# One decoder layer on eight cores: self attention with its transposes and value products interleaved, and the last FFN unit handled in halves

## The chip, the cores and the metric

The program runs on all 8 cores of one Trainium2 chip, in two dies of four. Each core takes 4 of the 32 batch rows and the cores do not talk to each other. The time is device microseconds (us) of the slowest core for one execution.

## The reference

For each batch row, x is 56 x 128 and the context 1500 x 96, all in fp32. Three steps follow each other, each with a residual sum and a layer norm:

```python
q, k, v = x @ Wq, x @ Wk, x @ Wv            # 16 heads of 8, 4 groups of keys and values
p = softmax(where(causal, q @ k.T * 8**-0.5, -inf))
x = layernorm(x + (p @ v) @ Wp.T + bp)      # self attention
q, k, v = x @ Wq, ctx @ Wk, ctx @ Wv        # 8 heads of 64
x = layernorm(x + softmax(q @ k.T / 8) @ v @ Wo + bo)   # cross attention
w = top 2 of softmax(x @ gate_w), normalised            # 8 experts and one shared
y = sum_e w[e] * (silu(x @ w_gate[e]) * (x @ w_up[e])) @ w_down[e] + shared(x)
x = layernorm(x + y)
```

## The kernel before, in words

A core's 4 batch rows are handled as two pairs p = 0 and 1 of 112 tokens. One list, `SCHEDULE` (lines 67 to 163), written by hand, names every stage as an item such as `("S4", 0, 2)`. Each engine walks the same list and executes those items for which it has a function, strictly in that order: PE (TensorE), ACT (ScalarE), DVE (VectorE), POOL (GpSimd), and SP, which issues the loads. Semaphores tie the engines together. So where an item stands in the list sets what is queued in front of it on every engine that takes part in it.

Self attention of a pair goes through these items:

- `fill` (line 713): bf16 products on zeros that nobody reads, which keep PE at work; with a second argument above 0 they wait for `vo_set`, the mark that `vo_out` (ACT, line 790) has emptied the bank they overwrite.
- `S0k`, `S0q`: keys, values and queries. ACT and DVE split each into a high and a low part (`k_low`, `q_low` on DVE).
- `S1` j = 0 to 3: scores (a mask product and a score product, 448 columns each); DVE takes the row maxima of each (line 897). The results alternate between two PSUM banks, so `S1` j+2 waits for the maxima of `S1` j.
- `S2`: four transposes of the maxima (line 499), which DVE adds to the queries (line 903).
- `S3` g = 0 to 3: transposed scores; ACT takes the exponential of each (line 752). Two banks alternate here as well.
- `S4` g = 0 to 3 (line 517): probabilities times values, one product for each group. Each uses 32 columns of the array and its own 32 rows of one bank. ACT copies the bank to `m_pl` once.
- `O`, `S5`, `S6`, `stats1`, `x1`, `S7`, `S8`: division, projection, residual sum (`x_rows`, made on POOL by `residual`, line 1099), layer norm, transposition and the queries of cross attention (`xq_hi`, `xq_lo`).

`prod_qk` and `prod_vo` (lines 601 and 612) multiply the cross-attention weight matrices with each other, in quarters; they wait for the loads `x_wqk` and `x_wvo`. `qk_out` and `vo_out` copy the results out. `max` items (PE line 622, DVE line 946) then find the maxima of the cross-attention scores: twelve of them, with other items put between them by the table `between` (lines 89 to 92). After them come the main loop over the context and the FFN.

The FFN has 18 units, 9 for each pair. Unit j is `gu` (gate and up products), `hid` (ACT silu, then DVE multiplication to 112 x 256), `turn` (two PE transposes into one bank), `split` (ACT high part, DVE low part) and `down` (PE). The last unit, j = 17, is followed by the last sum, the layer norm and the store.

The items concerned stand like this before the change:

```python
    add(("fill", 9, 0), ("S0k", 0), ..., ("S1", 0, 0), ("S1", 0, 1), ("prod_qk", 0), ("S1", 0, 2), ("S1", 0, 3),
        ("ct", 0, 0), ("prod_qk", 1), ("qk_out", 0), ("S2", 0), ("k_low", 1), ("q_low", 1), ("prod_qk", 2), ("ct", 0, 1))
    groups("S3", 0, 0, 1, 2, 3)
    add(("S1", 1, 0))
    groups("S4", 0, 0, 1, 2, 3)
    add(("prod_qk", 3), ("qk_out", 1), ("O", 0), ...
```

Of the kernel before, what the change touches and what calls it, by code (L numbers as in the profile page):

```python
# [6 lines left out]
ALU = mybir.AluOpType  # L7
# [42 lines left out]
UNITS = len(EXPERTS)  # L50
HW = 2 * PT
# [9 lines left out]
def schedule():  # L61
# [17 lines left out]
    add(("fill", 9, 0), ("S0k", 0), ("k_low", 0), ("masks", 0), ("S0q", 0), ("q_low", 0), ("masks", 1), ("S0k", 1),  # L79
        ("S0q", 1), ("S1", 0, 0), ("S1", 0, 1), ("prod_qk", 0), ("S1", 0, 2), ("S1", 0, 3), ("ct", 0, 0), ("prod_qk", 1),  # L80
        ("qk_out", 0), ("S2", 0), ("k_low", 1), ("q_low", 1), ("prod_qk", 2), ("ct", 0, 1))
    groups("S3", 0, 0, 1, 2, 3)
    add(("S1", 1, 0))
    groups("S4", 0, 0, 1, 2, 3)
    add(("prod_qk", 3), ("qk_out", 1), ("O", 0), ("ct", 0, 2), ("S1", 1, 1), ("S5", 0), ("S1", 1, 2), ("S6", 0),
        ("stats1", 0), ("S1", 1, 3), ("prod_vo", 0), ("prod_vo", 1), ("vo_out", 0), ("x1", 0), ("S2", 1), ("S7", 0),
        ("v", 0, 0), ("S8", 0, 0), ("S3", 1, 0), ("max", 0, 0), ("max", 0, 1), ("S8", 0, 1), ("w", 0))

    between = {3: [("S3", 1, 1), ("xq_lo", 0, 0)], 4: [("v", 0, 1), ("S3", 1, 2)],
# [96 lines left out]
def bass_decoder_layer(nc, x_t, x_n, ctx_n, ctx_t, s_w, s_wp_t, s_bias, x_wqk, x_wvo, gate_w, w_all, consts, out):  # L186
    with ExitStack() as ctx:
# [3 lines left out]
        def bits(ap):  # L191
            return ap.bitcast(F32)
# [131 lines left out]
        def wait(eng, s, n):  # L324

            if n > 0:
                eng.wait_ge(s, n)

        def bank_of(item):

            lane, k = turn(item)
            if item[0] == "Y" and item[2]:
                return ((ps_a[0], ps_a[1]), (ps_u, ps_b[1][:, 0, :]))[item[1]][item[2] - 1]
            if SCHEDULE.index(item) >= PROLOGUE:
                return side_ps
            return ((side_ps, ps_u), (ps_b[1][:, 0, :], ps_b[1][:, 1, :]))[lane][k % 2]
# [114 lines left out]
        def _(pe):  # L451
# [240 lines left out]
            def down(item, j):
# [7 lines left out]
                for half, w in enumerate(down_weights(j)):  # L700
                    rows = slice(half * PT, (half + 1) * PT)
# [18 lines left out]
            stages = {"S0q": S0q, "S0k": S0k, "S1": S1, "S2": S2, "S3": S3, "S4": S4, "O": O, "S5": S5, "S6": S6, "S7": S7,  # L720
# [9 lines left out]
        def _(act):  # L730
            act_f = nc.scalar.activation

            def copy(dst, src):
                return act_f(dst, src, ACT.Copy)  # L734
# [135 lines left out]
        def _(dve):  # L870
# [155 lines left out]
            def hid(item, j):  # L1026

                p, e = j // UNITS, EXPERTS[j % UNITS]
                dst, up = ring(hid_s, j, HID_RING, ED)[0:PT, :], gu_banks[j % 2][:, ED:2 * ED]
                silu = ring(silu_s, j, SILU_RING, ED)[0:PT, :]  # L1030
                dve.wait_ge(silu_set, j + 1)
                wait(dve, turned, j - HID_RING + 1)
                if e == EX:
                    ins = tt(dst, up, silu, ALU.mult)
                else:
                    dve.wait_ge(gate_set, p + 1)
                    ins = stt(dst, up, wt[p][:, e:e + 1], silu, ALU.mult, ALU.mult)  # L1037
                ins.then_inc(hid_set, 1)
# [34 lines left out]
        def _(pool):  # L1073
# [59 lines left out]
            stages = {"S0k": residual, "stats1": norm_of, "stats2": norm_of, "out": norm_of, "x1": x1, "ct": split_ct,  # L1133
# [76 lines left out]
```

## Time and profile before

| | |
|---|---|
| median of 3 runs | 154.28 us (154.26 to 155.99) |
| the profiled execution | 153.48 us; span of its slowest core 151.7 us |
| spans of the cores | 150.8 to 151.7 us |
| PE busy | 134.6 us, 89% of the span |
| DVE, ACT, POOL busy | 106.4, 91.2 and 68.7 us |

The span runs from the first to the last instruction of a core; 1.78 us of the profiled execution lie outside it. A timeline row gives the start and the length in us, the engine, the source line, the operation, what it writes and reads, how often (a row can merge neighbours), and in brackets how long the engine had been idle and what ended that. PE is the product, PEld the load of its stationary operand. The end of a product is modelled, so that the distance between starts says more than its length.

### The profile page before, as it was taken

To read this page: it belongs to the slowest core of one execution; us is meant where nothing else is said; L and a number is where in the kernel's file an instruction comes from. 1 tells how busy PE (TensorE), PEld (TensorE's weight loads), DVE (VectorE), ACT (ScalarE), POOL (GpSimd) and SP (SyncE) were. 2 spreads that over 40 slices of the span, in tenths; PEclk is the share of its full clock that TensorE was granted. 3 is DMA by queue.
4 is the path that set the end of the run, shared out by engine and by line. 5 is a ranking of instruction groups with operands and counts; after the bars stand their busy time and mean duration, and the time that the engine had idled before them with its cause. 6 is when DMAs were issued, how large, how long until landed. Compare 5 with 4: busy or idle time off the path is not lost.

```text
span 151.7 us, 2216 instructions; the slowest of 8 cores (150.8 to 151.7 us)
## 1 busy us (share of the span) xinstructions
PE 134.6 (89%) x735; PEld 103.3 (68%) x735; DVE 106.4 (70%) x222; ACT 91.2 (60%) x164; POOL 68.7 (45%) x74
## 2 busy tenths in 40 slices
PE   6968987997979969988999999998999979999960
PEld 2845555644758858766778688896887858768850
DVE  0357372979498764899878986597477696798652
ACT  3644625754696759794967958759559424443420
POOL 8911644469499666445639485243520011301001
PEclk9999999999999999999999999999999999999995
DMA  6799962033842513104250002100000000000000
GB/s 137 149 221 161 171 180 87 0 105 112 217 136 55 154 51 104 51 0 117 97 150 0 0 0 89 67 0 0 0 0 0 0 4 2 2 0 6 13 0 15
DMA packets 4675, 10.07 MB, mean 66 GB/s; under 512 B 660, under 2 KB 2884, under 8 KB 4664
## 3 DMA queue, kind: packets, MB, share of 16 engines
q1 hardware_dynamic: 4520, 9.78, 26.5%
q10 hardware_dynamic: 144, 0.15, 0.4%
q8 instruction: 6, 0.10, 0.3%
q14 instruction: 5, 0.04, 0.1%
HBM read 9.81 MB, written 0.11 MB: 65 GB/s over the span
## 4 chain that ended last, share of the span: by engine, by line
PE 55%; DVE 26%; DMA 6%; POOL 4%; issue 4%; ACT 3%; SPq 1%; POOLq 0%; DVEq 0%
DVE mx L946 7%; PE ps_a L622 6%; DVE p_lo L954 6%; DMA p_whole<-in_x_wqk 6%; PE ps_u L658 5%; PE ps_u L659 5%; PE ps_u L660 5%; PE ps_b L643 4%; PE ps_b L644 4%; PE ps_b L645 4%; DVE r_ln L971 3%; PE ps_a L676 2%; PE ps_a L678 2%; PE ps_b L708 2%; PE ps_a L677 2%
## 5 line engine op out<-in xcount | busy, mean ns | idle before, releaser
L946 DVE TENSOR_REDUCE mx<-ps_a 112x1 f32<-112x500 f32 x48 | 31.2, 672 | 9.4 <-PE ps_a L622 9.1
L954 DVE TENSOR_TENSOR p_lo<-p_whole,p_hi 125x896 fp32r<-125x896 f32 x24 | 31.4, 1313 | 5.5 <-ACT p_whole L833 5.5
L831 ACT ACTIVATE p_hi<-ps_b 125x896 fp32r<-125x896 f32 x24 | 22.1, 920 | 17.7 <-PE ps_b L645 17.6
L833 ACT ACTIVATE p_whole<-ps_b 125x896 f32<-125x896 f32 x24 | 21.9, 914 | 0.0
L622 PE MATMUL ps_a<-ct_hi,xq_hi 96*112 96x500 f32 x48 | 19.3, 422 | 2.6 <-DVE mx L946 2.2
L1117 POOL TENSOR_TENSOR v_lo<-v_raw,v_hi 125x384 fp32r<-125x384 f32 x12 | 13.2, 1102 | 13.8 <-ACT v_hi L734 13.8
L658 PE MATMUL ps_u<-p_hi,v_hi 125*97 125x448 f32 x48 | 18.3, 380 | 0.7 <-DVE p_lo L954 0.7
L1111 POOL TENSOR_TENSOR ct_lo<-ct_raw,ct_hi 96x500 fp32r<-96x500 f32 x12 | 16.7, 1398 | 3.7 <-ACT ct_hi L734 3.7
L643 PE MATMUL ps_b<-xq_hi,ct_hi 97*125 97x448 f32 x48 | 18.0, 375 | 0.3 <-ACT p_whole L833 0.3
L1091 POOL TENSOR_TENSOR rstd<-mv,eps 112x1 f32<-112x1 f32 x6 | 2.7, 458 | 33.0 <-DVE mv L922 33.0
L644 PE MATMUL ps_b<-xq_lo,ct_hi 96*125 96x448 f32 x48 | 17.7, 368 | 0.0
L660 PE MATMUL ps_u<-p_hi,v_lo 125*96 125x448 f32 x48 | 17.6, 366 | 0.0
L659 PE MATMUL ps_u<-p_lo,v_hi 125*97 125x448 f32 x48 | 17.6, 366 | 0.0
L645 PE MATMUL ps_b<-xq_hi,ct_lo 96*125 96x448 f32 x48 | 17.5, 365 | 0.0
L1123 POOL TENSOR_TENSOR gu_lo<-w_raw,gu_hi 128x768 fp32r<-128x768 f32 x6 | 12.0, 1994 | 10.4 <-ACT gu_hi L734 10.4
L846 ACT ACTIVATE p_s<-ps_a 112x256 f32<-112x256 f32 x18 | 6.9, 385 | 12.9 <-PE ps_a L678 12.8
L622 PEld LDWEIGHTS ps_a<-ct_hi,xq_hi 96*112 96x112 f32 x48 | 8.3, 174 | 7.0 <-issue 5.7
L1123 POOL TENSOR_TENSOR wd_hl<-w_raw,wd_hl 128x768 fp32r<-128x768 f32 x3 | 7.9, 2633 | 7.6 <-ACT wd_hl L734 7.6
L1037 DVE SCALAR_TENSOR_TENSOR ct_raw<-ps_a,wt,p_s 112x256 f32<-112x256 f32 x16 | 7.7, 482 | 4.2 <-ACT p_s L846 3.9
L643 PEld LDWEIGHTS ps_b<-xq_hi,ct_hi 97*125 97x125 f32 x48 | 8.9, 186 | 2.6 <-issue 0.7
L644 PEld LDWEIGHTS ps_b<-xq_lo,ct_hi 96*125 96x125 f32 x48 | 9.0, 188 | 0.9
L645 PEld LDWEIGHTS ps_b<-xq_hi,ct_lo 96*125 96x125 f32 x48 | 9.0, 188 | 0.9
(224 smaller groups left out, 287.2 us busy)
## 6 DMA issues: line engine op xcount, KB each, us to landing
w_raw<-in_w_all SPq DMA_DIRECT2D x9, 384.0 KB, 3.4
ct_raw<-in_ctx_t SPq DMA_DIRECT2D x12, 187.5 KB, 6.5
v_raw<-in_ctx_n SPq DMA_DIRECT2D x4, 562.5 KB
p_whole<-in_x_wqk SPq DMA_DIRECT2D x1, 448.0 KB, 8.4
p_whole<-in_x_wvo SPq DMA_DIRECT2D x1, 448.0 KB, 12.0
cst<-in_consts SPq DMA_DIRECT2D x1, 180.0 KB, 3.6
sw<-in_s_w ACTq DMA_DIRECT2D x1, 145.5 KB, 3.2
xt<-in_x_t SPq DMA_DIRECT2D x1, 112.0 KB, 3.4
```

The lines of the kernel that those rows point to most:

```text
L622: mm(ps_a[k % 2][0:PT, 0:CHUNK], xq_hi[0:CX, n, r * PT:(r + 1) * PT], ct_hi[0:CX, s, chunk * CHUNK:(chunk + 1) * CHUNK], start=True, stop= ...
L643: mm(dst, ct_hi[:, s, keys], xq_hi[:, n, :], start=True, stop=False)
L644: mm(dst, ct_hi[0:CX, s, keys], xq_lo[:, n, :], start=False, stop=False)
L645: ins = mm(dst, ct_lo[:, s, keys], xq_hi[0:CX, n, :], start=False, stop=True)
L658: mm(ps_u[0:CX + 1, 0:XR], v_hi[0:KT, s, t, :], hi, start=(t == 0), stop=False, skip_group_check=True)
L659: mm(ps_u[0:CX + 1, 0:XR], v_hi[0:KT, s, t, :], lo, start=False, stop=False, skip_group_check=True)
L660: ins = mm(ps_u[0:CX, 0:XR], v_lo[0:KT, s, t, :], hi, start=False, stop=(t == NT - 1), skip_group_check=True)
L831: act_f(p_hi[use % 3][0:KT, :, :], src, ACT.Exp, scale=X_SCALE)
L833: act_f(p_raw[use % 2][0:KT, :, :], src, ACT.Exp, scale=X_SCALE).then_inc(exp_raw, 1)
L946: reduce(mx[:, r, chunk:chunk + 1], ps_a[k % 2][0:PT, 0:CHUNK], AX.X, ALU.max).then_inc(a_max, 1)
L954: tt(p_lo[use % 3][0:KT, :, :], p_raw[use % 2][0:KT, :, :], bits(p_hi[use % 3][0:KT, :, :]), ALU.subtract).then_inc(plo_set, 1)
L1123: ptt(lo, w_source(i), bits(hi), ALU.subtract).then_inc(w_pool, 1)
```

## The change

- The list of the prologue: 6 fills in place of 9 at the start. `prod_qk` leaves its places between the `S1` items: quarter 0 goes behind `S2`, quarter 1 behind `S4`, quarters 2 and 3 behind the last `S1` of pair 1. `prod_vo` quarters 0 and 1 go behind `S7` and `S8`, and `vo_out` 0 behind the second half of `S8`.
- Three of the four transposes of `S2` for pair 0 become items `T` of their own between the `S1` items, with two single fills; their bank is now `ps_a[1]`. A third single fill goes in front of `S7`.
- `S4` of pair 0 is interleaved with `S3`: 0 behind `S3` 2, 1 behind `S3` 3, 2 and 3 behind `S1` of pair 1.
- `S3` 0 of pair 1 moves from in front of the first `max` to behind the third, in front of a fill.
- `residual` on POOL moves from the place of `S0k` to that of `O`.
- The last FFN unit: multiplication, transposes, high and low parts are made in two halves of 128 (then 112) columns; the two transposes go to two banks, so the unit waits for the low part of the unit before it. In `hid` the wait for silu comes last.

```diff
-    add(("fill", 9, 0), ("S0k", 0), ... 
-        ("S0q", 1), ("S1", 0, 0), ("S1", 0, 1), ("prod_qk", 0), ("S1", 0, 2), ("S1", 0, 3), ("ct", 0, 0), ("prod_qk", 1),
...
+    add(("fill", 6, 0), ("S0k", 0), ("k_low", 0), ("masks", 0), ("S0q", 0), ("q_low", 0), ("masks", 1), ("S0k", 1),
+        ("S0q", 1), ("S1", 0, 0), ("S1", 0, 1), ("S1", 0, 2), ("T", 0, 0), ("T", 0, 1), ("S1", 0, 3), ("fill", 1, 0),
+        ("T", 0, 2), ("fill", 1, 0), ("ct", 0, 0), ("S2", 0), ("k_low", 1), ("q_low", 1), ("ct", 0, 1), ("prod_qk", 0),
+        ("S3", 0, 0), ("S3", 0, 1), ("S3", 0, 2), ("S4", 0, 0), ("S3", 0, 3), ("S4", 0, 1), ("S1", 1, 0), ("S4", 0, 2),
+        ("S4", 0, 3), ("prod_qk", 1), ("qk_out", 0), ("ct", 0, 2), ("O", 0), ("S1", 1, 1), ("S5", 0), ("S1", 1, 2),
+        ("S6", 0), ("stats1", 0), ("S1", 1, 3), ("prod_qk", 2), ("prod_qk", 3), ("qk_out", 1), ("x1", 0), ("S2", 1),
+        ("fill", 1, 0), ("S7", 0), ("prod_vo", 0), ("S8", 0, 0), ("prod_vo", 1), ("v", 0, 0), ("max", 0, 0), ("max", 0, 1),
+        ("S8", 0, 1), ("vo_out", 0), ("w", 0))
+
+    between = {2: [("S3", 1, 0)], 3: [("S3", 1, 1), ("xq_lo", 0, 0)], 4: [("v", 0, 1), ("S3", 1, 2)],
...
+            def T(item, p, j):
+                if j == 0:
+                    pe.wait_ge(cst_ld, 16)
+                freed(pe, ("S1", p, j))
+                nc.tensor.transpose(bank_of(("S2", p))[:, j * PT:(j + 1) * PT], m_pl[p][0:PT, j, :], ident[0:PT, 0:PT])
...
-                for j in range(SJ):
+                for j in range(SJ) if p else (SJ - 1,):
...
-                wait(pe, h_lo_set, j - 1)
+                wait(pe, h_lo_set, j if j == LAST else j - 1)
                 pe.wait_ge(hid_set, j + 1)
...
                 for half in range(2):
+                    if j == LAST and half:
+                        pe.wait_ge(hid_set, j + 2)
...
-            stages = {"S0k": residual, "stats1": norm_of, "stats2": norm_of, "out": norm_of, "x1": x1, "ct": split_ct,
+            stages = {"O": residual, "stats1": norm_of, "stats2": norm_of, "out": norm_of, "x1": x1, "ct": split_ct,
```

## Rows read from the trace of the kernel before

**Rows 1.** Spans and mean granted clock of the cores.
```profile
core 1: 151.3 us, clock 0.995
core 5: 151.7 us, clock 0.990
```
**Rows 2.** Chain that ended last, core 5: start, us, what.
```profile
1.68 8.42 DMA p_whole<-in_x_wqk
```
**Rows 3.** Timeline of core 5, from the start to the first scores.
```profile
1.32 4.02 PE L718 MATMUL ps_a<-wd_hl 128*128 128x512 bf16 x9 [1.32 <-POOL wd_hl L1075]
...
3.97 0.71 ACT L734 ACTIVATE p_s<-sw 128x128 f32<-128x128 f32 x3 [1.31 <-DMA sw<-in_s_w]
...
5.73 0.35 ACT L745 ACTIVATE k_hi<-side,sw 128x112 fp32r<-128x112 f32 x1 [1.05 <-PE side L481]
...
8.56 0.40 PE L488 MATMUL side<-mask_b,ident_b 112*112 112x448 bf16 x1 [0.59 <-DVE q_s L881]
```
**Rows 4.** Timeline of core 5, two later fills.
```profile
37.97 0.61 PE L718 MATMUL ps_b<-wd_hl 128*128 128x512 bf16 x2
```
**Rows 5.** Timeline of core 1, the same stretch as rows 3.
```profile
4.94 0.71 ACT L734 ACTIVATE p_s<-sw 128x128 f32<-128x128 f32 x3 [2.27 <-DMA sw<-in_s_w]
...
6.07 0.36 ACT L745 ACTIVATE k_hi<-side,sw 128x112 fp32r<-128x112 f32 x1 [0.42 <-PE side L481]
```
**Rows 6.** Timeline of core 5, from the first maxima to their addition.
```profile
9.19 0.63 DVE L897 TENSOR_REDUCE m_pl<-side 112x4 f32<-112x448 f32 x1 [0.69 <-PE side L490]
...
10.15 0.68 PE L601 MATMUL ps_b<-p_whole 64*128 64x96 f32 x4 [0.60 <-DMA p_whole<-in_x_wqk]
...
11.40 0.63 DVE L897 TENSOR_REDUCE m_pl<-side 112x4 f32<-112x448 f32 x1 [1.05 <-PE side L490]
...
13.25 0.63 DVE L903 TENSOR_TENSOR q_hm<-side,q_s 128x448 fp32r<-128x448 f32 x1 [0.69 <-PE side L499]
```
**Rows 7.** Timeline of core 5, third S3, S1 of pair 1, S4 and its copy.
```profile
15.17 0.40 PE L507 MATMUL ps_u<-mask_b,ident_b 112*112 112x448 bf16 x1 [0.24 <-ACT p_s L752]
...
16.11 0.40 PE L488 MATMUL ps_b<-mask_b,ident_b 112*112 112x448 bf16 x1
...
16.64 1.15 PE L517 MATMUL ps_a<-p_s,v_s 112*32 112x448 f32 x8
...
17.82 0.55 ACT L734 ACTIVATE m_pl<-ps_a 128x448 f32<-128x448 f32 x1 [1.03 <-PE ps_a L517]
```
**Rows 8.** Timeline of core 5, S4 of pair 1 and what follows.
```profile
31.72 0.96 PE L517 MATMUL ps_b<-p_s,v_s 112*32 112x448 f32 x8
...
32.61 0.48 PE L622 MATMUL ps_a<-ct_hi,xq_hi 96*112 96x500 f32 x1
```
**Rows 9.** Line 517, core 5: count, ns min/median/max, first and last start in us.
```profile
L517 PE MATMUL ps_b<-p_s,v_s x8: 539/551/563, 31.7 to 32.1; 112*32 112x448 f32 x8
```
**Rows 10.** Timeline of core 5, POOL and DVE before the first residual sum.
```profile
14.44 0.88 POOL L1099 TENSOR_TENSOR x_rows<-xn,bias 112x128 f32<-112x128 f32 x2 [6.37 <-DMA bias<-in_s_bias]
...
19.50 1.24 POOL L1111 TENSOR_TENSOR ct_lo<-ct_raw,ct_hi 96x500 fp32r<-96x500 f32 x1 [1.77 <-ACT ct_hi L734]
...
21.15 0.29 DVE L917 TENSOR_TENSOR ps_u<-ps_u,x_rows 112x128 f32<-112x128 f32 x1
```
**Rows 11.** Timeline of core 5, from S8 to the first fill among the maxima.
```profile
24.22 0.98 PE L556 MATMUL ps_u<-x1t,qk_prod 128*96 128x112 f32 x8 [0.45 <-ACT x1t L734]
...
26.36 2.58 DVE L946 TENSOR_REDUCE mx<-ps_a 112x1 f32<-112x500 f32 x4 [2.48 <-PE ps_a L622]
...
27.35 0.54 ACT L734 ACTIVATE xq_hi<-side 96x448 fp32r<-96x448 f32 x1 [1.13 <-PE side L556]
27.47 0.39 PE L718 MATMUL ps_b<-wd_hl 128*128 128x512 bf16 x1
```
**Rows 12.** Timeline of core 5, the end of the FFN.
```profile
145.08 0.38 DVE L1042 TENSOR_TENSOR v_lo<-ps_b,v_hi 128x224 fp32r<-128x224 f32 x1
...
145.31 0.39 PE L688 MATMUL ps_b<-cst,ct_raw 112*128 112x112 f32 x2 [0.47 <-DVE ct_raw L1037]
```

More of the change, by code:

```diff
@@ L50 @@
 UNITS = len(EXPERTS)
+LAST = PAIRS * UNITS - 1
 HW = 2 * PT
@@ L75, in groups @@
         add(*((name, p, g) for g in gs))
-    add(("fill", 9, 0), ("S0k", 0), ("k_low", 0), ("masks", 0), ("S0q", 0), ("q_low", 0), ("masks", 1), ("S0k", 1),
-        ("S0q", 1), ("S1", 0, 0), ("S1", 0, 1), ("prod_qk", 0), ("S1", 0, 2), ("S1", 0, 3), ("ct", 0, 0), ("prod_qk", 1),
[L81 to L89, printed above, removed]
+    add(("fill", 6, 0), ("S0k", 0), ("k_low", 0), ("masks", 0), ("S0q", 0), ("q_low", 0), ("masks", 1), ("S0k", 1),
[5 rows of a table added]
+        ("fill", 1, 0), ("S7", 0), ("prod_vo", 0), ("S8", 0, 0), ("prod_vo", 1), ("v", 0, 0), ("max", 0, 0), ("max", 0, 1),
+        ("S8", 0, 1), ("vo_out", 0), ("w", 0))
+    between = {2: [("S3", 1, 0)], 3: [("S3", 1, 1), ("xq_lo", 0, 0)], 4: [("v", 0, 1), ("S3", 1, 2)],
                5: [("S3", 1, 3), ("xq_lo", 0, 1)], 6: [("v", 0, 2), ("prod_vo", 2)],
@@ L333, in bank_of @@
                 return ((ps_a[0], ps_a[1]), (ps_u, ps_b[1][:, 0, :]))[item[1]][item[2] - 1]
+            if item == ("S2", 0):
+                return ps_a[1]
             if SCHEDULE.index(item) >= PROLOGUE:
@@ L380, in ring, with parts, turned_half @@
             return buffer[:, j % slots * width:(j % slots + 1) * width]
+        def parts(j, width):
+            if j == LAST:
+                return [slice(0, width // 2), slice(width // 2, width)]
+            return [slice(0, width)]
+        def turned_half(j, half):
+            return turn_banks[(j + (half if j == LAST else 0)) % 2][:, half * PT:(half + 1) * PT]
         def down_weights(j):
@@ L687, in turn_hid @@
                 for half in range(2):
-                    ins = nc.tensor.transpose(turn_banks[j % 2][:, half * PT:(half + 1) * PT],
+                    if j == LAST and half:
+                        pe.wait_ge(hid_set, j + 2)
+                    ins = nc.tensor.transpose(turned_half(j, half),
                                               hid[0:PT, half * 128:(half + 1) * 128], ident[0:PT, 0:PT])
-                ins.then_inc(turned, 1)
+                    if j == LAST or half:
+                        ins.then_inc(turned, 1)
             def down(item, j):
@@ L700, in down @@
                 for half, w in enumerate(down_weights(j)):
+                    if j == LAST and half:
+                        pe.wait_ge(h_lo_set, j + 2)
                     rows = slice(half * PT, (half + 1) * PT)
@@ L718, in fill @@
                     mm(ps_b[0][:, stage - 1, :] if stage else ps_a[0][:, :], warm[:, 0:128], warm[:, :], start=True, stop=True)
-            stages = {"S0q": S0q, "S0k": S0k, "S1": S1, "S2": S2, "S3": S3, "S4": S4, "O": O, "S5": S5, "S6": S6, "S7": S7,
+            stages = {"S0q": S0q, "S0k": S0k, "S1": S1, "T": T, "S2": S2, "S3": S3, "S4": S4, "O": O, "S5": S5, "S6": S6, "S7": S7,
                       "S8": S8, "mrow": mrow, "Y": Y, "X2T": X2T, "logits": logits, "prod_qk": prod_qk,
@@ L848, in split_hid @@
             def split_hid(item, j):
-                act.wait_ge(turned, j + 1)
                 wait(act, down_done, j - H_RING + 1)
-                copy(ring(h_hi, j, H_RING, HW), turn_banks[j % 2]).then_inc(h_hi_set, 1)
+                for half, cols in enumerate(parts(j, HW)):
+                    act.wait_ge(turned, j + 1 + half)
+                    copy(ring(h_hi, j, H_RING, HW)[:, cols], turned_half(j, half) if j == LAST else turn_banks[j % 2])\
+                        .then_inc(h_hi_set, 1)
             stages = {"S0q": S0q, "S0k": S0k, "S3": S3, "S4": S4, "S5": S5, "S7": S7, "S8": S8, "mrow": mrow, "X2T": X2T,
@@ L1030, in hid @@
                 silu = ring(silu_s, j, SILU_RING, ED)[0:PT, :]
+                wait(dve, turned, j - HID_RING + 1)
+                if e != EX:
+                    dve.wait_ge(gate_set, p + 1)
                 dve.wait_ge(silu_set, j + 1)
[L1032 to L1038, printed above, removed]
+                for cols in parts(j, ED):
+                    if e == EX:
+                        ins = tt(dst[:, cols], up[:, cols], silu[:, cols], ALU.mult)
+                    else:
+                        ins = stt(dst[:, cols], up[:, cols], wt[p][:, e:e + 1], silu[:, cols], ALU.mult, ALU.mult)
+                    ins.then_inc(hid_set, 1)
             def split_hid(item, j):
-                dve.wait_ge(h_hi_set, j + 1)
-                tt(ring(h_lo, j, H_RING, HW), turn_banks[j % 2], bits(ring(h_hi, j, H_RING, HW)), ALU.subtract)\
-                    .then_inc(h_lo_set, 1)
+                for half, cols in enumerate(parts(j, HW)):
+                    dve.wait_ge(h_hi_set, j + 1 + half)
+                    tt(ring(h_lo, j, H_RING, HW)[:, cols], turned_half(j, half) if j == LAST else turn_banks[j % 2],
+                       bits(ring(h_hi, j, H_RING, HW)[:, cols]), ALU.subtract).then_inc(h_lo_set, 1)
             def last(item, p):
```

2 lines of the change are left out of this document (removed).

## The prediction

> **What bounds the kernel now.** I read the spans of the cores first, then the chain of waits from its start, then the timeline of the prologue engine by engine. The cores differ by when they start, not by how they work [rows 1], and the time is that of the slowest, core 5. There the chain begins with the load of `x_wqk`, which lands 8.42 us after its issue at 1.68 [rows 2]; `prod_qk` 0 starts at 10.15, when it lands, and `S1` 2 stands behind it on PE [rows 6]. The maxima of `S1` 0 were out at 9.19 + 0.63 = 9.82, so `S1` 2 could have started then; its own maxima come at 11.40, and DVE adds the turned maxima at 13.25 [rows 6]. From there one stage releases the next up to the maxima of cross attention, and what comes later hangs on that: a us won or lost in the prologue is a us of the kernel, unless another wait takes its place.
>
> **The change part by part.** All times are of core 5 unless I say otherwise; every sum is in us.
>
> Fewer fills. Nine fills take 4.02 from 1.32; their starts lie (4.02 - 0.63) / 8 = 0.42 apart if the last one lasts 0.63. Two later fills take 0.61 together, so they lie 0.22 apart [rows 3, 4]. 512 columns in 0.42 are the 1.2 GHz level, in 0.22 the 2.4 GHz level: PE starts slow. Six fills end at 1.32 + 6 x 0.42 = 3.9. The weights of self attention are there at 3.97 on core 5, but at 4.94 on core 1 [rows 3, 5]. With `k_hi` some 0.9 behind the first product while the level is low (core 1: from about 5.1, where nine fills end, to 6.07), it starts at 5.1 on core 5 in place of 5.73, and at 5.9 on core 1 in place of 6.07. `S1` follows `k_hi` by 8.56 - 5.73 = 2.83, a chain through DVE that the change leaves alone. Gain: 0.65 on core 5, 0.2 on core 1.
>
> `prod_qk` out of the way, transposes ahead. With `S1` 0 at s, its maxima end at s + 1.26 (9.82 - 8.56), `S1` 2 starts 0.05 later and its maxima 0.63 after that, at s + 1.95 or 10.50 in place of 11.40: 0.9 gained. At the end one transposition is left where four stood, some 0.1 each: 0.3 gained. Two transposes stand in front of `S1` 3: 0.1 lost. The addition comes 3.6 after s in place of 13.25 - 8.56 = 4.7. On core 5 both parts together give 0.65 + 1.1 = 1.75. Core 1 was 0.4 earlier than core 5 at the end [rows 1], so its addition came at about 12.9; afterwards it is at 6.07 + 2.83 - 0.2 + 3.6 = 12.3: 0.6 gained. The slowest core sets the time, and afterwards that is one whose weights come late, so the gain is not that of core 5. I take 1.2, between the ends 0.6 and 1.75. `prod_qk` 0 now runs while DVE adds (0.63 for 0.68 of products) and costs nothing as long as its load is there by then; `prod_qk` 1 runs during the copy to `m_pl` as quarter 3 did, and quarters 2 and 3 stand where `prod_vo` stood.
>
> `S4` between the `S3`. This is the largest term. Each of the four products uses 32 columns of the array, in two passes. All eight passes start within 0.4 although each lasts 0.54 [rows 9]: the four groups run side by side. From the first start to the next product of another kind all four need 32.61 - 31.72 = 0.89 [rows 8]. A group by itself then needs between 0.89 / 4 = 0.22, if the four shared one stream, and the whole 0.89. I take 0.89, since a pass of one group is as long as the pass it overlaps with. `S4` starts 16.64 - 16.11 = 0.53 behind a pair of score products [rows 7]. Before: `S3` 2 at 15.17, `S4` at 16.64, copy at 17.82. After, on the same clock: `S3` 2 at 15.17, `S4` 0 at 15.70, `S3` 3 at 16.59, `S4` 1 at 17.12, `S1` of pair 1 at 18.01, `S4` 2 and 3 at 18.54, copy some 1.0 later (0.96 of row 31.72) at 19.5. ACT's exponential of `S3` 3 is done well before `S4` 3. Loss: 1.7. With 0.22 for a group it is 18.54 - 2 x 0.67 = 17.2 and the copy at 18.2: 0.4 lost. Nothing hides this: the copy releases `O`, and the chain goes on from there.
>
> `residual` on POOL. It leaves the front of POOL's queue, where it waited 6.37 for the biases and held `ct_lo` back. The loads of the next context, which `ct_lo` releases on SP, go out some 4 earlier; they stay behind loads issued before them and nothing waits for them there, so this is worth nothing. In its new place it stands behind `ct_lo` 2: 19.50 + 1.24 + 0.46 = 21.20, plus some 0.07 for the hand-over, where DVE added at 21.15 [rows 10]. Loss 0.12, between 0 and 0.3.
>
> `prod_vo` around `S8`. PE waited 0.45 before `S8` 0 for the copy of `x1t` [rows 11]; quarter 0, like four passes of `prod_qk` 0.68 long with its tail [rows 6], fills that wait and overruns it by 0 to 0.25. I take 0.15. Quarter 1 fits into the wait for `xq_hi`.
>
> The fill behind `max` 2. It waits for `vo_out` 0, which now stands on ACT behind the copy of `S8` 1. That copy starts at 27.35 and lasts 0.54; `vo_out` after it takes about what the copy to `m_pl` takes, 0.55; so the fill starts at 28.45 to 28.5 in place of 27.47 [rows 7, 11]. `max` 3, the other `S3` of pair 1 and all later maxima are queued behind it on PE. `S3` 0 of pair 1, moved there, covers 0.4 of the wait but was work that fitted into a wait before. DVE has four maxima in a row in 2.58 from 26.36 [rows 11], the fourth at 28.3: it now comes about 1.0 later and there is no pause behind it. Loss 1.0, between 0.3 (if DVE had slack that I don't see) and 1.1.
>
> The last FFN unit. Both banks are in use, so the first transposition now also waits for `v_lo` of the unit before: 145.08 + 0.38 = 145.46 plus some 0.1 for the longer split multiplication, against 145.31 [rows 12]. About 0.35 is lost there, and the overlap of the halves gives 0.25 back. I take 0.1 lost, between 0.3 gained and 0.4 lost. The wait for silu put last costs nothing.
>
> Sum: -1.2 + 1.7 + 0.12 + 0.15 + 1.0 + 0.1 = +1.9. The profiled execution took 153.48, 0.8 below the median of the runs, 154.28; the sum makes it 155.4, and the median 156.2. I put 156.1, a shade lower since losses can be absorbed by waits I don't see.
>
> **The rivals.** *Late clock* (slower by over 2%). PE has less work in its first 6 us, and on core 1 it now stands still from 3.9 to 4.9. If the level rises only after `S1`, each pair of score products costs 0.37 more (448 columns at both levels), three pairs in series in `S1` and two in `S3`: 1.9, which gives 158.0; if it lasts into `S4`, more. For it: [rows 3, 4], PE does start slow. Against: at the start PE still has 6 fills and then four groups of projections with little pause. The Trainium skill (TensorE: Matmul & The Clock Gate, Part 1) has the slow level as the default which sustained activity releases; by that rule the three fills taken away could be what kept the start short, and no row here shows a start with fewer. *Products in the gaps* (faster side). If groups of `S4` cost 0.22 and two of them hide in PE's waits for exponentials, the term falls from 1.7 to 0.2; with the full gain of 1.75 the time is 156.1 - 1.5 - 0.55 = 154.0, and 153.2 if the fill's wait is also absorbed. It decides at about 0.3 for a group alone. For it: PE does wait for the exponentials before `S3` 2 [rows 7]; against: [rows 9]. *Wait for `vo_out` absorbed*: 156.1 - 0.7 = 155.4, if the maxima behind have slack.
>
> **How the numbers follow.** Forecast 60%, with its own range of 155.3 to 157.1 (gain 0.6 to 1.75, small terms at their ends); late clock 17%; products in the gaps 15%; `vo_out` absorbed 8%. Low 153.3 leaves out the best cases of the second rival, high 158.0 half of the first, together under 2 in 10. A change of 2%, 3.1 us, is about what a measurement of this kernel can tell from none: the lines are 151.2 and 157.4. Over 157.4 lie most of the late clock and a little of the forecast: 0.17. Under 151.2 all terms would have to be wrong: 0.03. Within: 0.80.
>
> **What would show it.** In the profile after: `k_hi` near 5.1 on most cores; the addition of line 903 about 3.6 after the first `S1`; `S4` in three separate clusters, each about 0.9 long, and the copy to `m_pl` over 5 after the first `S3` (17.82 - 13.9 = 3.9 before); the fill behind `max` 2 starting right at the end of `vo_out`, with DVE idle about 1 before the fourth maximum; DVE's first residual sum right behind POOL's `x_rows`. If `S4` 0 and 1 are short and `S3` 3 follows `S3` 2 in half a us, the largest term is wrong. If score products of 448 columns lie 0.37 apart after 8 us, the clock came late.

## The result and the profile after

The changed kernel took 156.89 us (median of 10 runs, 156.68 to 157.92), the kernel before 154.27 us on the same chip: ratio 1.0186, 95% interval 1.016 to 1.0212. So it is slower by 1.9%, at the edge of the 2% line; the interval reaches over it. The profiled execution took 156.51 us. Some executions fall into a slower state of the chip; the ratios and the counts of executions here and below leave them out.

The spans of the cores after:

```profile
core 0: 153.0 us, clock 0.993
core 1: 154.6 us, clock 0.993
...
core 5: 154.7 us, clock 0.995
...
core 7: 153.4 us, clock 0.995
```

Before, all cores lay within 0.9 us [rows 1 has the two latest]. After, they form two groups: six cores end at 153.0 to 153.4, cores 1 and 5 at 154.6 and 154.7. The timeline of PE on core 0, start and length in us, shows an early core:

```profile
1.32 2.74 PE L740 MATMUL ps_a<-wd_hl 128*128 128x512 bf16 x6 [1.32 <-POOL wd_hl L1102]
4.16 0.50 PE L492 MATMUL side<-xt,sw 128*128 128x112 f32 x2
...
5.94 1.12 PE L482 MATMUL ps_b<-xt,p_s 128*128 128x112 f32 x8
...
7.66 0.40 PE L500 MATMUL side<-mask_b,ident_b 112*112 112x448 bf16 x1 [0.59 <-DVE q_s L905]
```

and the timeline of core 5 a late one, with DVE's and ACT's rows of the stages that the prediction named:

```profile
4.16 0.77 PE L492 MATMUL side<-xt,sw 128*128 128x112 f32 x2
...
5.21 0.35 ACT L767 ACTIVATE k_hi<-side,sw 128x112 fp32r<-128x112 f32 x1 [0.97 <-PE side L493]
...
7.49 2.03 PE L482 MATMUL ps_b<-xt,p_s 128*128 128x112 f32 x8
...
7.62 0.68 DVE L905 SCALAR_TENSOR_TENSOR q_s<-q_hm,sw,ps_u 128x448 fp32r<-128x448 f32 x1 [0.36 <-ACT q_hm L756]
...
9.31 0.57 PE L500 MATMUL side<-mask_b,ident_b 112*112 112x448 bf16 x1
...
13.11 0.62 DVE L927 TENSOR_TENSOR q_hm<-ps_a,q_s 128x448 fp32r<-128x448 f32 x1 [0.41 <-PE ps_a L516]
```

The same eight projection products take 1.12 us on core 0 and 2.03 on core 5: PE is still at the 1.2 GHz level there. `k_hi` is at 5.21, in time, but `S1` starts 9.31 - 5.21 = 4.10 later in place of 2.83. `S1` does not wait for DVE here as it does on core 0 (0.59 behind `q_s`): `q_s` is done at 7.62 + 0.68 = 8.30, and PE is busy with the projections until 9.31.

The first record of the high level is at 4.2 to 5.1 us on the six early cores and at 9.10 and 9.74 on the two late ones; before, it was at 4.3 to 6.7 on all. Below, a late core is one that gets the high level only after 9 us. The other executions have between three and six cores over 154.4 us, so by the spans the time is that of a late core in each of them; only the one profile shows the clock itself.

The stretch from `S3` to the copy to `m_pl`, core 5:

```profile
13.79 0.40 PE L524 MATMUL ps_u<-mask_b,ident_b 112*112 112x448 bf16 x1
...
15.55 0.94 PE L534 MATMUL ps_a<-p_s,v_s 112*32 112x448 f32 x2
16.42 0.40 PE L524 MATMUL side<-mask_b,ident_b 112*112 112x448 bf16 x1
...
16.95 0.94 PE L534 MATMUL ps_a<-p_s,v_s 112*32 112x448 f32 x2
17.82 0.40 PE L500 MATMUL ps_b<-mask_b,ident_b 112*112 112x448 bf16 x1
...
18.34 0.95 PE L534 MATMUL ps_a<-p_s,v_s 112*32 112x448 f32 x4
19.22 0.46 PE L618 MATMUL ps_b<-p_whole 64*128 64x96 f32 x2
...
19.34 0.54 ACT L756 ACTIVATE m_pl<-ps_a 128x448 f32<-128x448 f32 x1 [1.74 <-PE ps_a L534]
```

One group of `S4` by itself (two passes) holds PE for 16.42 - 15.55 = 0.87 us, as long as the last cluster with two groups (19.22 - 18.34). Three clusters stand where one stood [rows 7]; the stretch is 19.34 - 13.79 = 5.55 long in place of 3.89.

POOL and DVE at the residual sum, core 5:

```profile
22.21 0.45 POOL L1126 TENSOR_TENSOR x_rows<-xn,bias 112x128 f32<-112x128 f32 x1
...
22.77 0.30 DVE L941 TENSOR_TENSOR ps_u<-ps_u,x_rows 112x128 f32<-112x128 f32 x1
```

POOL makes the sum of input and bias only now, and DVE follows 0.11 behind its end [rows 10].

The fill behind `max` 2 and the fourth maximum, core 5:

```profile
29.54 0.58 ACT L756 ACTIVATE vo_prod<-ps_b 96x512 f32<-96x512 f32 x1
...
30.18 0.39 PE L740 MATMUL ps_b<-wd_hl 128*128 128x512 bf16 x1 [0.41 <-ACT vo_prod L756]
...
30.83 0.68 DVE L970 TENSOR_REDUCE mx<-ps_a 112x1 f32<-112x500 f32 x1 [0.74 <-PE ps_a L639]
```

The fill starts at the end of `vo_out` (29.54 + 0.58 = 30.12), and DVE stands still for 0.74 where it had four maxima in a row [rows 11].

Where the 3.0 us between the two slowest cores came from (core 5 in both kernels; span 151.70 before, 154.73 after; the early cores each against the same core before):

| stretch | forecast | measured |
|---|---|---|
| start to the addition of the maxima | -1.2 (-0.6 to -1.75) | -0.14; the six early cores -0.9 to -1.8 |
| `S3` to the copy to `m_pl` | +1.7 | +1.66 |
| copy to the residual sum | +0.12 | +0.10 |
| `S7` to the first maxima product | +0.15 | +0.12 |
| first maxima product to the first scores | +1.0 | +0.83 |
| first scores to the last FFN unit | 0 | +0.33, all of it in the FFN units |
| last FFN unit to the last sum | +0.1 | +0.12 |

### The profile page after: what moved, and what is told of

It reads as the page before. It is cut to its first block, busy times and chain, and to the rows that moved or that the text cites. A ratio compares the mean times of both kernels' runs of the same rounds, so it can differ in the third digit from the quotient of the medians.

```text
span 154.7 us, 2220 instructions; the slowest of 8 cores (153.0 to 154.7 us)
## 1 busy us (share of the span) xinstructions
PE 138.7 (90%) x735; PEld 105.3 (68%) x735; DVE 107.0 (69%) x224; ACT 91.5 (59%) x165; POOL 68.6 (44%) x74
## 4 chain that ended last, share of the span: by engine, by line
PE 59%; DVE 27%; POOL 5%; issue 4%; ACT 2%; POOLq 0%; DVEq 0%
DVE mx L970 7%; DVE p_lo L978 6%; PE ps_a L639 5%; PE ps_u L675 5%; PE ps_u L676 4%; PE ps_u L677 4%; PE ps_b L660 4%; PE ps_b L661 4%; PE ps_b L662 4%; DVE r_ln L995 3%; PE ps_a L693 2%; PE ps_b L730 2%; PE ps_a L695 2%; PE ps_b L707 2%; DVE m_pl L921 2%
## 5 line engine op out<-in xcount | busy, mean ns | idle before, releaser
L868 ACT ACTIVATE p_s<-ps_a 112x256 f32<-112x256 f32 x18 | 6.9, 384 | 13.1 <-PE ps_a L695 12.0
L1063 DVE SCALAR_TENSOR_TENSOR ct_raw<-ps_a,wt,p_s 112x256 f32<-112x256 f32 (+1 forms) x17 | 7.8, 466 | 4.6 <-ACT p_s L868 4.3
```

## The experiments

Each kernel is the changed one or the one before with one edit, unless more is said; the kernel before had a median of 154.3 us beside each of them.

**1. `S4` in one cluster.**

```diff
-        ("S3", 0, 0), ("S3", 0, 1), ("S3", 0, 2), ("S4", 0, 0), ("S3", 0, 3), ("S4", 0, 1), ("S1", 1, 0), ("S4", 0, 2),
+        ("S3", 0, 0), ("S3", 0, 1), ("S3", 0, 2), ("S3", 0, 3), ("S1", 1, 0), ("S4", 0, 0), ("S4", 0, 1), ("S4", 0, 2),
         ("S4", 0, 3), ...
```

> The changed kernel with S4 of pair 0 put back behind all four S3 and S1 of pair 1, as one cluster; everything else as changed. Theory (each cluster of S4 costs about 0.9 us whatever the number of groups in it): one cluster in place of three, S3 0 to the copy to m_pl falls from 5.55 to about 3.9 us, and the time by about 1.65 us, from 156.9 to about 155.2. Rival (a group costs a quarter, the rest of the 5.55 us is the slow clock of core 5): the stretch stays over 5 us on core 5, and the time changes by less than 0.4 us.

Measured: 155.15 us, 1.74 less than the changed kernel; ratio to before 1.008 (1.0051 to 1.011). Timeline of core 0, a late core here:

```profile
13.98 0.40 PE L524 MATMUL ps_u<-mask_b,ident_b 112*112 112x448 bf16 x1
...
16.70 1.14 PE L534 MATMUL ps_a<-p_s,v_s 112*32 112x448 f32 x8
17.76 0.68 PE L618 MATMUL ps_b<-p_whole 64*128 64x96 f32 x4
...
17.87 0.54 ACT L756 ACTIVATE m_pl<-ps_a 128x448 f32<-128x448 f32 x1 [1.03 <-PE ps_a L534]
```

All four groups hold PE for 1.06 us, and the stretch is 17.87 - 13.98 = 3.89, the value of before. The core started as late as core 5 of the changed kernel (`S1` at 9.31), so the slow clock has no part in it. The early cores of the changed kernel say the same: 5.54 to 5.57 there.

**2. The same interleaving alone, in the kernel before.**

```diff
-    groups("S3", 0, 0, 1, 2, 3)
-    add(("S1", 1, 0))
-    groups("S4", 0, 0, 1, 2, 3)
+    add(("S3", 0, 0), ("S3", 0, 1), ("S3", 0, 2), ("S4", 0, 0), ("S3", 0, 3), ("S4", 0, 1), ("S1", 1, 0), ("S4", 0, 2),
+        ("S4", 0, 3))
```

> The kernel before with only S4 of pair 0 interleaved with S3, in the order of the change. Theory (a cluster of S4 costs about 0.9 us whatever the number of groups in it, and nothing hides it): S3 0 to the copy to m_pl grows from 3.9 to about 5.55 us and the time by 1.65, to 155.9. Rival (part of it was owed to the slow clock or to prod_qk standing elsewhere): less than +0.8.

Measured: 155.82 us, +1.5; ratio 1.011 (1.0077 to 1.0144). `S3` 0 to the copy is 5.54 us on core 0 (13.54 to 19.08). Undone in one kernel and made in the other, the edit is worth 1.5 to 1.7 us: the theory holds.

**3. `vo_out` early.**

```diff
-        ... ("v", 0, 0), ("max", 0, 0), ("max", 0, 1), ("S8", 0, 1), ("vo_out", 0), ("w", 0))
+        ... ("vo_out", 0), ("v", 0, 0), ("max", 0, 0), ("max", 0, 1), ("S8", 0, 1), ("w", 0))
```

> The changed kernel with vo_out 0 moved ahead on ACT, in front of the copy of the second half of S8. Theory (the fill behind max 2 waits for vo_out, and the maxima queue behind it on PE): the stretch from the first maxima product to the first scores of the main loop falls from 13.2 back to about 12.4 us, the time by about 0.8 us, and the PE wait of 0.78 us for vo_prod is gone. Rival (the stretch is longer because S3 0 of pair 1 was moved into it, not because of the wait): the wait goes but the stretch stays above 13 us. Second rival: xq_hi of the second half, now behind vo_out, is late by 0.55 us and delays the maxima of the next context by as much; then nothing is won.

Measured: 156.48 us, and 156.38 over the four executions that the ratio keeps: 0.5 less than the changed kernel where 0.8 was expected. The wait for `vo_out` is gone, yet the stretch is 12.65 us on core 5 and not 12.4 (13.22 in the changed kernel). So the wait is a cause, but something else stands in that stretch; run 9 finds a second wait there.

**4. Silu first again.**

```diff
+                dve.wait_ge(silu_set, j + 1)
                 wait(dve, turned, j - HID_RING + 1)
                 if e != EX:
                     dve.wait_ge(gate_set, p + 1)
-                dve.wait_ge(silu_set, j + 1)
```

> The changed kernel with the waits of the FFN multiplication in the old order, silu first and the gate last. Theory (of several waits the last in the code becomes an instruction of its own, which then stands between the end of silu and the multiplication): the multiplication starts 0.03 us after silu in place of 0.13, the 18 units take 0.3 us less, the time falls by 0.3 us, to about 156.6. Rival (the order is free, and the FFN is longer for another reason): the units take as long as in the changed kernel, and the time does not change.

Measured: 156.51 us, 0.38 less than the changed kernel. Timeline of ACT and DVE around one unit, the changed kernel, core 5:

```profile
132.56 0.38 ACT L868 ACTIVATE p_s<-ps_a 112x256 f32<-112x256 f32 x1 [0.70 <-PE ps_a L695]
...
133.08 0.48 DVE L1063 SCALAR_TENSOR_TENSOR ct_raw<-ps_a,wt,p_s 112x256 f32<-112x256 f32 x1 [0.55 <-ACT p_s L868]
```

and with silu first, core 6:

```profile
132.84 0.38 ACT L868 ACTIVATE p_s<-ps_a 112x256 f32<-112x256 f32 x1 [0.70 <-PE ps_a L695]
...
133.26 0.48 DVE L1063 SCALAR_TENSOR_TENSOR ct_raw<-ps_a,wt,p_s 112x256 f32<-112x256 f32 x1 [0.55 <-ACT p_s L868]
```

Silu ends at 132.94 and the multiplication starts 0.14 later; with silu first it ends at 133.22 and the multiplication starts 0.04 later. Nearly the same, 0.07 to 0.10, is lost in every unit in which DVE waits for silu. In the trace of the changed kernel a wait instruction of 0.05 us stands for itself at the line of the wait that is last in the code. The Trainium skill (Perfetto Trace Analysis, Identifying Dependency Chains) says that an instruction with waits on several engines may get wait instructions put in front of it; the trace agrees, and here it costs 0.10 us because the wait that ends last is the one set apart.

**5 and 6. Nine fills at the start.** One kernel in two runs, each with a profile.

```diff
-    add(("fill", 6, 0), ("S0k", 0), ...
+    add(("fill", 9, 0), ("S0k", 0), ...
```

> The changed kernel with nine fills at the start in place of six. Theory (the three fills taken away let PE stand still before the projections on the cores whose inputs come late, and their clock then rose only at 9.1 to 9.7 us): all cores have the high level by about 6.7 us, no core has S1 later than 8.9 us, the slowest core gains 0.6 to 0.9 us, and the cores that were early (S1 at 7.7 to 8.1) lose about 0.6 to 0.9 us; the spans of the cores come to lie within 1 us; time about 156.1. Rival (the late clock does not hang on the fills but on the core or on chance): one or two cores still rise at 9 us or later, and the time stays at 156.9 or goes up.

> The changed kernel with nine fills once more, for a second profile: in four of its six executions one or two cores ended at 155.8 with a mean clock of 0.979, and the profile of the first run had none of them. Theory one (the clock falls for a while in mid-run on that core): the record of the granted clock has a stretch at the low level in the middle, and S1 is at 8.9 at the latest. Theory two (the core starts late): its S1 stands after 9.3 us. If no core ends over 155 the question stays open.

Measured: eight executions, four of them 155.96 to 156.18 us, as expected, and four 157.59 to 157.68. The median of the first run is 157.6, no gain over the changed kernel. Both profiles fell on executions of the first kind. No core is late in them: `S1` starts at 8.08 to 8.88 on all 16 cores, and the first record of the high level lies between 4.3 and 7.1 us. Timeline of PE on the core where it came latest (second profile, core 5):

```profile
1.32 4.02 PE L740 MATMUL ps_a<-wd_hl 128*128 128x512 bf16 x9 [1.32 <-POOL wd_hl L1102]
...
5.79 1.74 PE L482 MATMUL ps_u<-xt,p_s 128*128 128x112 f32 x8
...
7.72 1.12 PE L482 MATMUL ps_b<-xt,p_s 128*128 128x112 f32 x8
8.88 0.40 PE L500 MATMUL side<-mask_b,ident_b 112*112 112x448 bf16 x1
```

The level changes within the first eight projection products (1.74 in place of 1.12 or 2.03). So the late starts hang on the three fills. That PE stands still without them, as the theory had it, is not borne out: from 1.3 to 9.3 us of the changed kernel PE is busy for 7.89 of 8.00 us on core 5, a late core, and for 6.83 to 7.03 on the six early ones. The four longer executions have one or two cores at 155.8 or 155.9 with a mean clock of 0.979. No profile caught one. A mean as low (0.980 and 0.981) belongs to a clock that falls in mid-run in run 7; that this is the cause here was not shown.

**7. Two more fills in the middle of the projections, in the kernel before.**

```diff
-        ... ("S0q", 0), ("q_low", 0), ("masks", 1), ("S0k", 1), ...
+        ... ("S0q", 0), ("q_low", 0), ("fill", 2, 0), ("masks", 1), ("S0k", 1), ...
```

> The kernel before with the same two fills added between the queries of pair 0 and the keys of pair 1, nothing else. Theory (the kernel before, too, has one core with a late clock in most executions, the one that ends at 152.5 where the others end at 150.5 to 151.5): that core disappears, and the time falls from 154.3 to about 153.3. Rival (the core that ends at 152.5 is late for another reason): the time stays at 154.3, or rises by up to 0.3.

Measured: 154.52 us, ratio 1.0003 (0.9981 to 1.0026): the theory is wrong, the core that ends after the others stays. But this profile caught such cores, 0 and 1 (152.8 and 152.9 us). Core 1 in stretches of time; the columns are the busy times of PE, PEld, DVE, ACT and POOL, then PEclk, the granted clock, DMA share and GB/s:

```profile
22.00:24.00 2.00, 1.26 (x9) 0.69 (x7) 1.37 (x3) 0.86 (x3) 1.20 (x3) 1.00 0.36 119
24.00:26.00 2.00, 1.85 (x10) 1.72 (x10) 0.00 (x0) 0.65 (x3) 0.93 (x1) 0.59 0.00 0
26.00:28.00 2.00, 2.00 (x9) 1.39 (x8) 0.85 (x2) 0.85 (x2) 0.00 (x0) 0.56 0.00 0
28.00:30.00 2.00, 1.99 (x13) 1.27 (x12) 1.68 (x4) 1.48 (x4) 0.13 (x1) 1.00 0.00 0
```

It does not start late: its `S1` is at 9.20 us, 0.3 behind the latest core of before, and the addition of the maxima at 13.18, where core 5 of before has 13.25. Its clock falls to the low level at 24.4 us, for 3.4 us, after PE had been busy for only 1.26 of 2.00 us, where it waits for the layer norm in front of `S7` and for the copy in front of `S8`. From `S8` to the first maxima product this core needs 2.21 us (24.15 to 26.36) in place of 1.61, and from there to the first scores 12.93 in place of 12.39.

The waits alone do not bring the fall. In the profile of before PE is as little busy there, 1.10 to 1.34 us on the eight cores, and the clock stays up on all of them; core 5, the same columns:

```profile
22.00:24.00 2.00, 1.34 (x10) 0.76 (x8) 1.44 (x3) 0.78 (x3) 1.21 (x3) 1.00 0.53 165
```

What decides between the two was not shown. That most executions of the kernel before have such a fall is argued from their spans and clocks, as no profile of that kernel holds one: in 43 of its 56 executions beside these runs the slowest core ended at 152.4 us or later, in the other 13 at 151.3 to 151.8; in 41 of the 43 that core has a mean clock of 0.981 to 0.983, where the two cores caught here have 0.980 and 0.981. The profile of before is of the second kind, and the 0.8 us between it and the median, which the prediction carried along, fits this fall of the clock. In the changed kernel PE is busier there, and the clock of core 5 stays up:

```profile
22.00:24.00 2.00, 1.98 (x13) 1.46 (x12) 1.78 (x5) 0.00 (x0) 0.89 (x4) 1.00 0.47 137
24.00:26.00 2.00, 1.70 (x11) 1.10 (x11) 1.07 (x3) 0.75 (x2) 0.99 (x2) 1.00 0.08 23
26.00:28.00 2.00, 1.98 (x15) 1.59 (x15) 0.00 (x0) 0.95 (x2) 0.00 (x0) 1.00 0.00 0
```

No core in the other executions of the changed kernel has a mean clock under 0.985 either. The interleaving alone (run 2) does not keep the clock up: on four of its eight cores the clock fell at 25.5 to 25.8 us, and they ended at 153.7 to 153.9 where the others ended at 152.7 to 153.1.

**8. Two fills around `S7`, in the kernel before.**

```diff
-        ... ("x1", 0), ("S2", 1), ("S7", 0), ("v", 0, 0), ("S8", 0, 0), ...
+        ... ("x1", 0), ("S2", 1), ("fill", 1, 0), ("S7", 0), ("fill", 1, 0), ("v", 0, 0), ("S8", 0, 0), ...
```

> The kernel before with one fill in front of S7 of pair 0 and one behind it, nothing else. Theory (in the kernel before, one core in most executions has its clock fall at about 24 us, where PE waits for the layer norm in front of S7 and for the copy in front of S8, and ends 1.2 us later than the rest; work put into these waits keeps the clock up): no core ends over 152.0, and the time falls from 154.3 to 153.2 to 153.5. Rival (the clock falls for other reasons): a core at 152.5 remains, and the time stays at 154.3 or rises by the 0.2 to 0.4 that the fills delay S8.

Measured: 153.53 us; ratio 0.9978 (0.9934 to 1.0021), so on the time alone it is not told from no change. The spans say more: no core of the 11 executions counted ended at 152.4 to 152.7 any more; eight executions ended at 151.4 to 151.8, and in three one core ended at 153.1 or 153.2 with a mean clock of 0.980. So late ends are rarer, 3 of 11 in place of 43 of 56, which supports that work in these waits keeps the clock up; whether the three are the same fall or another was not caught. Timeline of PE, core 1:

```profile
22.61 0.38 PE L718 MATMUL ps_a<-wd_hl 128*128 128x512 bf16 x1
23.11 0.29 PE L547 MATMUL side<-cst,x_ln 112*128 112x112 f32 x1
23.23 0.38 PE L718 MATMUL ps_a<-wd_hl 128*128 128x512 bf16 x1
23.84 0.98 PE L556 MATMUL ps_u<-x1t,qk_prod 128*96 128x112 f32 x8 [0.23 <-ACT x1t L734]
```

The fills delay nothing: `S7` to `S8` is 0.73, as before (23.49 to 24.22).

**9. The losses taken back.** The changed kernel with nine fills, `S4` in one cluster, silu first, the last unit whole (`LAST = -1`), the residual at its old place, and without the fill behind `max` 2:

```diff
-            if k in (2, 5, 6, 8, 9, 10):
+            if k in (5, 6, 8, 9, 10):
                 add(("fill", 1, 1))
```

> The changed kernel with its losses taken back: nine fills, S4 in one cluster, silu waited for first, the last FFN unit whole, the residual on POOL at its old place, and no fill behind max 2 (so that nothing waits for vo_out there). What stays of the change is the order of S1, the early transposes and the products behind them. Theory (the stretches add up): against the run with nine fills (slowest core 154.2 where no core has the late clock, 155.8 where one has) it is -1.65 -0.8 -0.35 -0.1 -0.1 = -3.0 us, so cores end at 151.2 at most without and at 152.8 with a late clock, and the time is 153.0 or 154.6, the second more often. Rival (something else of the new order costs too): over 155.0.

Measured: 153.80 us in 11 executions between 153.67 and 153.98; ratio 0.9975 (0.996 to 0.9991), faster than before by 0.25%. No core is late in any of them and none has a mean clock under 0.987. But cores end at up to 152.2 and not 151.2, because the first maxima product to the first scores takes 13.1 us without any wait for `vo_out`. Timeline, core 5:

```profile
28.43 0.97 ACT L774 ACTIVATE p_s<-ps_b 112x448 f32<-112x448 f32 x2
...
29.01 0.40 PE L524 MATMUL ps_b<-mask_b,ident_b 112*112 112x448 bf16 x1 [0.75 <-ACT p_s L774]
```

`S3` 2 of pair 1 waits for the exponential of `S3` 0, which ACT does only at 28.43, behind `vo_out` and the weights. Before, `S3` 0 stood in front of the maxima. This second wait of the change hid behind the first one: with the fill gone the stretch is only 0.12 shorter than in the changed kernel (13.10 in place of 13.22). Nor is this kernel's path shorter than that of before: the 13 executions of before without a late end took 153.12 to 153.62 us, less than any of run 9. What run 9 gains on the median is the late end that it lacks.

**10. The same with the two fills of run 7.**

```diff
-        ... ("S0q", 0), ("q_low", 0), ("masks", 1), ("S0k", 1), ...
+        ... ("S0q", 0), ("q_low", 0), ("fill", 2, 0), ("masks", 1), ("S0k", 1), ...
```

> As the run before it, and with two more fills between the queries of pair 0 and the keys of pair 1, where PE later waits 0.4 to 0.6 us for DVE anyway. Theory (in each execution some core has its products of 448 columns at the slow level because PE had only fp32 projections between the fills and S1): no core is late, S1 starts at 9.0 at the latest on every core, the spans of all executions lie within about 1 us, and the time is 153.0 to 153.4 in nearly all executions. Rival (the late clock has nothing to do with the fills): a core is late as often as without the two fills, and the median is 0.2 to 0.4 above that run.

Measured: 154.00 us (153.59 to 154.13), 0.2 above run 9. No late core here, but none in run 9 either, so it says nothing for the two fills.

**11. The two fills in the changed kernel, with six at the start.** The edit of run 10.

> The changed kernel, six fills at the start as changed, with two more fills between the queries of pair 0 and the keys of pair 1; nothing else. Theory (the late cores are late because PE does only fp32 projections from the end of the six fills to S1): no core has its S1 later than 9.0 us, the cores' spans all lie between 153.0 and 153.9, and the time falls from 156.9 to between 155.2 and 155.7. Rival (only the length of the first row of fills counts): cores with S1 at 9.3 us or later and spans over 154.5 remain in nearly every execution, and the time stays within 0.4 of 156.9.

Measured: 157.53 us, slower than the changed kernel by 0.6. Five of eight cores of the profile are late, with the first record of the high level at 9.3 to 10.7 us; the other three have it at 4.0 to 5.1. Timeline of PE on core 2:

```profile
6.80 1.06 PE L740 MATMUL ps_a<-wd_hl 128*128 128x512 bf16 x2
...
8.31 2.03 PE L482 MATMUL ps_b<-xt,p_s 128*128 128x112 f32 x8
10.13 0.58 PE L500 MATMUL side<-mask_b,ident_b 112*112 112x448 bf16 x1
```

On a late core the two fills run at the low level, take 0.85 up to the next product (at 7.65) and delay `S1` by 0.8 (10.13 against 9.31). Two fills at 6.8 us do not make up for the three at the start: the late cores remain, as the rival had it, though the time rose by 0.6 and not by its 0.4 at most.

**12. `S3` 0 of pair 1 back in front of the maxima,** in run 9's kernel:

```diff
-        ... ("S8", 0, 0), ("prod_vo", 1), ("v", 0, 0), ("max", 0, 0), ("max", 0, 1), ("S8", 0, 1), ("vo_out", 0), ("w", 0))
+        ... ("S8", 0, 0), ("S3", 1, 0), ("v", 0, 0), ("max", 0, 0), ("max", 0, 1), ("S8", 0, 1), ("w", 0))
...
-    between = {2: [("S3", 1, 0)], 3: [("S3", 1, 1), ...
+    between = {2: [("prod_vo", 1)], 3: [("vo_out", 0), ("S3", 1, 1), ...
```

> The kernel that took the losses back (nine fills, no two more), with S3 0 of pair 1 put back in front of the first maxima product, the second quarter of prod_vo in its place behind max 2, and vo_out behind it. Theory (with the fill's wait gone, the second of the two waits that the change put there shows: the exponential of S3 0 now stands on ACT behind vo_out and the weights, and S3 2 of pair 1 waits 0.75 us for it): the stretch from the first maxima product to the first scores falls from 13.1 to about 12.4 us, the time from 153.8 to about 153.1. Rival (the stretch is long because vo_out and S3 both stand in it, in whatever order): above 12.9, and the time stays at 153.6 or more.

Measured: 153.49 us, ratio 0.9972 (0.9933 to 1.0012); the stretch is 12.82 us on core 5. Timeline, core 5:

```profile
26.88 0.67 PE L629 MATMUL ps_b<-p_whole 64*96 64x128 f32 x4
27.48 0.48 PE L639 MATMUL ps_a<-ct_hi,xq_hi 96*112 96x500 f32 x1
...
28.00 0.68 DVE L970 TENSOR_REDUCE mx<-ps_a 112x1 f32<-112x500 f32 x1 [0.33 <-PE ps_a L639]
```

The wait of 0.75 is gone, and a third stands there: the quarter of `prod_vo` that I moved in front of the fourth maxima product delays it, and DVE waits 0.33. In two of 12 executions one core ended at 153.2 or 153.3 with a mean clock of 0.980, as in run 8. Of the kernels with the new order of `S1`, runs 9, 10 and 12 end below the kernel before; run 9 alone does so by more than its interval, for the reason given there.

## Why the prediction was right or wrong

The time, 156.89, came out 0.8 above the forecast of 156.1 and inside the range. Of the six terms of the sum five came within 0.2 us, and the first was mis-sized by 1.06; the order of the waits, put at nothing, cost 0.33; and the base was misread.

- **Fewer fills, products out of the way, transposes ahead: mis-sized on the slowest core.** The forecast was -1.2. The six early cores gained 0.9 to 1.8, with `S1` 2.83 behind `k_hi` and the addition 3.6 behind `S1`, as worked out. The slowest core gained 0.14. The step that failed is "the slowest core sets the time, and afterwards that is one whose weights come late": it is one whose clock comes late. That was the rival *Late clock*, which the prediction priced at 1.9 and gave 17%. It came about, as 1.27 us at `S1` (4.10 - 2.83) and 0.2 up to the addition (3.80 in place of 3.6), and by the spans in every execution. The rival priced it in the wrong place, in the score products of `S1` and `S3`. Most of it was lost in the projections before them, which hold PE for 1.01 us after the chain through DVE is done (8.30 to 9.31); `S3` ran at the high level, and the time stayed under the rival's 158.0. My argument against it, that four groups of projections with little pause follow the fills, did not hold: with six fills those run at the low level to their end, or nearly, on a late core. The Trainium skill (TensorE: Matmul & The Clock Gate, Part 1) has sustained activity as what releases the slow level. The profiles agree only in part: there is no late core among 72 with nine fills at the start and there are 18 among 40 with six, but core 5 kept PE busy for 7.89 of 8.00 us and got the high level at 9.74, and two fills at 6.8 us did not bring it sooner on a late core (run 11). Why one core of the six-fill kernels is early and another late was not shown. Beside this the slip in the first sum is small: 1.32 + 6 x 0.42 is 3.84 and not 3.9, the fills ended at 4.06, and `k_hi` came at 5.21 for 5.1.
- **`S4` between the `S3`: right.** +1.66 for 1.7, by the step that a group alone costs as much as all. Runs 1 and 2 show it from both sides.
- **`residual` on POOL: right.** POOL's `x_rows` at 22.21 is followed by DVE's sum at 22.77; +0.10 for 0.12.
- **`prod_vo` around `S8`: right.** +0.12 for 0.15.
- **The fill behind `max` 2: near in size, half of the mechanism.** +0.83 for 1.0, and the wait that it named is there. The sentence that `S3` 0 of pair 1 "covers 0.4 of the wait" missed that its exponential now stands on ACT behind `vo_out` and the weights, a wait of 0.75 that shows once the first is gone. So taking the fill away shortened the stretch by 0.12 (run 9), and `vo_out` earlier gave 0.5 us and not 0.8 (run 3).
- **The last FFN unit: right,** +0.12 for 0.1: the first transposition starts 0.97 behind the multiplication in place of 0.63, which loses 0.34, and the halves give 0.22 back.
- **"The wait for silu put last costs nothing": wrong.** It cost 0.33 over the FFN units in the profile and 0.38 in run 4. I looked at the order of the waits as a matter of logic and not at which of them becomes an instruction of its own.
- **The base.** I added the 0.8 between the profiled execution and the median as if it were a constant. By the spans and clocks it is a fall of the clock at 24 us in most executions of before (runs 7 and 8), which the changed kernel does not have. Without either clock event the change costs near what the forecast says: core 7, early, ends at 153.42, which with the 1.78 us outside the span is 155.20; the forecast against the profiled execution was 155.4. There, too, terms offset each other: core 7 has its addition 1.49 earlier than core 5 of before, for a forecast of 1.2, and pays the 0.33 of silu. The late start then adds 1.3 in the profiled execution (156.51) and 1.7 at the median, and the 0.8 carried along made up for about half of that. So the closeness of 156.1 to 156.89 is partly luck: two errors that oppose each other.

The rivals *Products in the gaps* and *Wait for `vo_out` absorbed* fell: `S4` costs 0.87 for a group, and 0.83 of the wait stayed.

Open: what the cores at 155.8 us of runs 5 and 6, and those at 153.1 to 153.3 of runs 8 and 12, do; no profile caught one. Also open is what makes the clock of one core rise late, or fall at 24 us, where that of another core with the same work does not. Why a group of `S4` alone holds PE as long as two was measured, not explained.

## What to carry to other kernels

Before a sum is made against a profile, look at how the spans of the cores spread over several executions: where the profiled one lacks a core that most others have, the base is not the median. Products that nobody reads may be what the clock of the whole prologue hangs on, even where PE stays busy without them, so removing them is to be costed on the core with the worst start; and a wait that is taken away shows the next one on another engine's queue, so follow the queue of every engine that a moved item runs on. Of several waits in front of one instruction, put the one that ends last where it costs no instruction of its own.

## What the runs showed of the hardware

- With six fills the first record of the high level comes at 4.0 to 5.6 us or at 9.1 to 10.7 us, never between, on the 40 cores of five profiles (the changed kernel, runs 1, 3, 4 and 11). With nine it comes at 4.0 to 7.3 us on all 72 cores of nine profiles.
- On a late core PE was busy for 7.89 of the 8.00 us from 1.3 to 9.3, nearly all after 4.2 us with fp32 projections, and stayed at the low level (core 5 of the changed kernel).
- On six cores of two profiles (runs 2 and 7) the clock fell in mid-run, for 3.4 us each time; on core 1 of run 7 that cost 0.60 us from `S8` to the first maxima product and 0.54 from there to the first scores.
- DVE's multiplication starts 0.14 us behind the end of silu where the wait for silu is the last of several in the code, and 0.04 behind it where it is the first.
- One 32-column group of value products holds PE for 0.87 us and two groups 0.88. Four hold it for 0.89 in pair 1, where a maxima product follows [rows 8], and for 1.05 to 1.08 in pair 0, where `prod_qk` follows.
